# Attention outputs of seven quads turned through another ring of PSUM banks and divided on another engine

**Profiler page.** How to read it: one execution, slowest core, us unless ns; L and a number is a source line. 1 busy time by engine, 2 the same in 40 slices (tenths; PEclk the granted TensorE clock), 3 DMA queues, 4 the chain that set the end, 5 groups by cost and what they waited for, 6 DMA issues and landing times.

```text
span 515.1 us, 10408 instructions
## 1 busy us (share of the span) xinstructions
PE 492.9 (96%) x4170; PEld 228.3 (44%) x4170; DVE 448.2 (87%) x648; ACT 361.4 (70%) x698; POOL 72.8 (14%) x93
## 2 busy tenths in 40 slices
PE   7999999999889999999999999999999999998897
PEld 6454466665433333333333333333333333333576
DVE  5999979948989999999999999999999999922873
ACT  2817224456348888888888888888888888889531
POOL 4499800002300010001001000000000000000000
PEclk9999999999979999999999999999999999999999
DMA  8100000055200211002003003002000000000002
GB/s 207 52 3 2 6 3 2 1 208 174 109 1 20 67 49 38 2 24 62 3 3 83 3 3 83 3 1 70 17 1 3 2 2 3 1 3 0 1 20 63
DMA packets 14110, 17.97 MB, mean 35 GB/s; under 512 B 3599, under 2 KB 10174, under 8 KB 13550
## 3 DMA queue, kind: packets, MB, share of 16 engines
q1 hardware_dynamic: 13036, 16.58, 10.8%
q0 software_dynamic: 240, 0.46, 0.5%
q10 hardware_dynamic: 786, 0.27, 0.2%
HBM read 11.70 MB, written 5.24 MB: 33 GB/s over the span
## 4 chain that ended last, share of the span: by engine, by line
PE 86%; DVE 6%; ACT 4%; DMA 2%; SPq 1%; issue 1%; ACTq 0%
PE ps L1387 31%; PE ps L1438 26%; PE ps L1166 8%; PE ps L1176 7%; DVE mx L1037 4%; PE ps L1188 2%; PE ps L1405 2%; ACT gate L782 2%; PE ps L1153 2%; PE ps L1213 1%; PE ps L1199 1%; PE ps L1362 1%; PE ps L1224 1%; ACT acc L782 1%; DMA x<-in_L_attn_a_x 1%
## 5 line engine op out<-in xcount | busy, mean ns | idle before, releaser
L1037 DVE TENSOR_REDUCE mx<-ps 128x1 f32<-128x1024 f32 x256 | 311.9, 1224 | 13.3 <-PE ps L1387 10.7
L1387 PE MATMUL ps<-kt,qt 62*128 62x512 f32 x512 | 186.1, 449 | 4.5 <-DVE mx L1037 4.1
L1405 PE MATMUL ps<-qt,kt 64*128 64x512 f32 x512 | 183.9, 451 | 0.1
L782 ACT ACTIVATE acc<-ps 128x512 f32<-128x512 f32 x256 | 138.1, 602 | 26.7 <-PE ps L1405 21.6
L782 ACT ACTIVATE gate<-ps 128x512 f32<-128x512 f32 x256 | 138.2, 603 | 21.0 <-PE ps L1405 17.9
L1387 PEld LDWEIGHTS ps<-kt,qt 62*128 62x128 f32 x512 | 76.3, 186 | 102.0 <-DVE mx L1037 70.3
L1438 PE MATMUL ps<-gate,val 128*32 128x256 f32 (+1 forms) x976 | 81.3, 405 | 3.8 <-ACT gate L782 3.8
L1438 PE MATMUL ps<-acc,val 128*32 128x256 f32 (+1 forms) x976 | 80.5, 402 | 0.9 <-ACT acc L782 0.9
L1405 PEld LDWEIGHTS ps<-qt,kt 64*128 64x128 f32 x512 | 75.7, 186 | 11.4 <-ACT gate L782 5.1
L524 POOL TENSOR_TENSOR nm_s<-nm,nm_s 16x128 f32<-16x128 f32 x16 | 7.6, 475 | 251.3 <-ACT nm L759 251.3
L1438 PEld LDWEIGHTS ps<-gate,val 128*32 128x32 f32 x976 | 19.3, 108 | 47.4 <-issue 24.1
(11 more groups left out here) (189 smaller groups left out, 409.6 us busy)
## 6 DMA issues: line engine op xcount, KB each, us to landing
qt<-q_scr SPq DMA_DIRECT2D x64, 64.0 KB
kt<-k_scr SPq DMA_DIRECT2D x32, 128.0 KB
x<-in_L_attn_a_x SPq DMA_DIRECT2D x4, 256.0 KB, 5.5
q_scr<-attn SPq DMA_DIRECT2D x4, 256.0 KB, 2.3
k_scr<-attn SPq DMA_DIRECT2D x4, 256.0 KB, 2.5
q_scr<-gate SPq DMA_DIRECT2D x4, 256.0 KB, 2.1
k_scr<-gate SPq DMA_DIRECT2D x4, 256.0 KB, 2.5
qt<-nm_s SPq DMA_DIRECT2D x64, 4.0 KB
```

What stands on the lines that cost most here:

```text
L782: act.activation(pexp[step % NPB][:, j, :], bank(e_bank(slot)), ACT.Exp, scale=SCALE).then_inc(e_read, 1)
L1037: dve.tensor_reduce(mx[:, item % 2, at:at + 1], pair(lo), AX.X, ALU.max).then_inc(m_read, 1)
L1387: mm = pe.matmul(bank(m_banks(M_UNIT[u])[keys]), qt[r][rows, half, jj, c * P:(c + 1) * P], kt[r][rows, jj, keys, :], start=True, stop=True)
L1405: pe.matmul(bank(e_bank(slot)), kt[r][rows, jj, s // TC, s % TC * P:(s % TC + 1) * P], qt[r][rows, half, jj, :], start=True, stop=True).th ...
```

**Old kernel.**

| what | value |
|---|---|
| time, median of 3 runs | 517.49 us (517.01 to 519.97) |
| span of the profiled execution | 515.1 us |
| TensorE busy | 492.9 us, 96% |
| VectorE busy | 448.2 us, 87% |
| ScalarE busy | 361.4 us, 70% |
| GpSimd busy | 72.8 us, 14% |
| maxima of the units on VectorE (L1037) | 256, 311.9 us, 1224 ns each |
| exponentials on ScalarE (L782) | 512, 276.3 us, 602 and 603 ns each |
| division of the turned outputs on VectorE (L1047) | 16, 380 to 404 ns each |
| reciprocals of the row sums on VectorE (L1043) | 8, 347 to 349 ns each |
| copies of the output bank on ScalarE (L765) | 8, 577 to 597 ns each |

**Task.**

```
qkv = jnp.transpose((x @ qkv_w.T + qkv_b).reshape(B, S, H, 3 * hd), (2, 0, 3, 1))
q, k, v = jnp.split(qkv, 3, axis=2)
scores = jnp.einsum('hbds,hbdt->hbst', q, k) / jnp.sqrt(jnp.float32(hd))
w = jax.nn.softmax(scores, axis=-1)
attn = jnp.einsum('hbst,hbdt->hbsd', w, v)
attn = jnp.transpose(attn, (1, 3, 0, 2)).reshape(B, S, E)
return attn @ out_w.T + out_b
```

**Patch.** For the seven quads whose output is turned inside the attention stage, TensorE writes the transposes to a slot of the exponentials' ring; ScalarE copies them to a new SBUF tile `o_tok` ahead of the exponentials of the same step; VectorE takes the reciprocals from that tile, two units later than before (`RECIP_AFTER`); GpSimd does the two divisions per quad. The eighth quad keeps the old path, in a fixed pair of banks.

```diff
--- before.py
+++ after.py
@@ -73,6 +73,7 @@
 TURN_FIRST_AT = HT + 2
 TURN_MAX_STEP, TURN_MAX_AFTER = BT - LEAD // 2, 2
 TURN_O_AT = 2
+RECIP_AFTER = 2
 COPY_O_AFTER = 2
 HEADS = (2, 3, 0, 1)
 LAST_HEAD = 1
@@ -100,7 +101,7 @@
         for s in range(BT):
             u = HT * (hn + 1) + LEAD + 2 * s
             if s == TURN_O_AT and hn % 2 == 0 and hn:
-                turned_o[hn // 2 - 1] = next(m)
+                turned_o[hn // 2 - 1] = next(e)
             for at, j in enumerate(heads(hn, s)):
                 if (s, at) == (TURN_MAX_STEP, TURN_MAX_AFTER) and hn + 1 < NI:
                     turned_max[hn + 1] = next(e)
@@ -150,6 +151,8 @@
 def m_banks(slot):
     if slot < PAIRED:
         return EARLY_MBANKS[slot % 2]
+    if slot == M_TURN_O[NQ - 1]:
+        return MBANKS[1]
     return LEAD_MBANKS[slot - PAIRED] if slot < HT + LEAD else MBANKS[slot % 2]
 
 
@@ -252,6 +255,7 @@
         pexp = [b.rearrange("p k l -> p (k l)").rearrange("p (j c) -> p j c", j=QH) for b in pexp]
         o_sb = sb("o_sb", [P, CH])
         o_rc = sb("o_rc", [P, TC, QH, 2])
+        o_tok = sb("o_tok", [P, CH])
         attn = sb("attn", [P, NQ, HD, QH * BT])
 
         relu = gate_f[:, 0:NR * CH].rearrange("p (i c) -> p i c", i=NR)
@@ -317,7 +321,7 @@
         o_copied = sem("o_copied")
 
         m_mm, m_read, shift_high, shift_split = sem("m_mm"), sem("m_read"), sem("shift_high"), sem("shift_split")
-        attn_flat = sem("attn_flat")
+        attn_flat, o_turned, attn_ready = sem("attn_flat"), sem("o_turned"), sem("attn_ready")
         ao_biased, stored = sem("ao_biased"), sem("stored")
 
         x_src = x_d.rearrange("b (i p) d -> p (b i) d", p=P)
@@ -523,6 +527,16 @@
                 pool.wait_ge(e_read, E_TURN_MAX[hn] + 1)
                 pool.tensor_tensor(nm_s[:, 1, :], nm[:, :], nm_s[:, 0, :], ALU.subtract).then_inc(shift_split, 1)
 
+            def norm_o(n):
+
+                pool.wait_ge(rc_ready, n + 1)
+                o = o_tok[:, :].rearrange("p (c j f w) -> p c j f w", c=TC, j=QH, f=2)
+                dst = attn[:, n, :, :].rearrange("p d (j c) -> p c j d", j=QH)
+                for f in range(2):
+                    ins = pool.tensor_tensor(dst[:, TC * f:TC * (f + 1), :, :], o[:, :, :, f, 0:HD],
+                                             o_rc[:, :, :, f].unsqueeze(3).broadcast_to([P, TC, QH, HD]), ALU.mult)
+                ins.then_inc(attn_ready, 1)
+
             second_part(2, 0)
             second_part(2, 1)
             quad_v(0)
@@ -535,6 +549,8 @@
                     quad_v(n + 1)
                 if n < NCH:
                     bias_rows(n)
+                if n:
+                    norm_o(n - 1)
                 split_shift(2 * n + 1)
                 if n + 1 < NQ:
                     split_shift(2 * n + 2)
@@ -761,8 +777,14 @@
             def copy_o(n):
                 act.wait_ge(pv_mm, (n + 1) * 2 * BT)
                 if n:
-                    act.wait_ge(m_mm, M_TURN_O[n - 1] + 1)
+                    act.wait_ge(e_mm, M_TURN_O[n - 1] + 1)
                 act.activation(o_sb[:, :], bank(O_BANK), ACT.Copy).then_inc(o_copied, 1)
+
+            def take_o(n):
+                act.wait_ge(e_mm, M_TURN_O[n] + 1)
+                if n:
+                    act.wait_ge(attn_ready, n)
+                act.activation(o_tok[:, :], bank(e_bank(M_TURN_O[n])), ACT.Copy).then_inc(e_read, 1)
 
             negate(0)
             act.activation(warm[:, :], ident[:, 0:1], ACT.Exp)
@@ -774,6 +796,8 @@
                     step = hn * BT + s
                     if step >= NPB:
                         act.wait_ge(pv_mm, step - NPB + 1)
+                    if n and half == 0 and s == TURN_O_AT:
+                        take_o(n - 1)
                     for at, j in enumerate(heads(hn, s)):
                         if (s, at) == (TURN_MAX_STEP, TURN_MAX_AFTER) and hn + 1 < NI:
                             negate(hn + 1)
@@ -1036,9 +1060,18 @@
                 at = (2 * a + jj) * TC + c
                 dve.tensor_reduce(mx[:, item % 2, at:at + 1], pair(lo), AX.X, ALU.max).then_inc(m_read, 1)
 
-            def norm_o(n):
+            def recip_o(n):
+
+                dve.wait_ge(e_read, M_TURN_O[n] + 1)
+                if n:
+                    dve.wait_ge(attn_ready, n)
+                o = o_tok[:, :].rearrange("p (c j f w) -> p c j f w", c=TC, j=QH, f=2)
+                dve.reciprocal(o_rc[:, :, :, :], o[:, :, :, :, HD]).then_inc(rc_ready, 1)
+
+            def last_norm_o(n):
 
                 dve.wait_ge(m_mm, M_TURN_O[n] + 1)
+                dve.wait_ge(attn_ready, n)
                 o = bank(m_banks(M_TURN_O[n])[0]).rearrange("p (c j f w) -> p c j f w", c=TC, j=QH, f=2)
                 dve.reciprocal(o_rc[:, :, :, :], o[:, :, :, :, HD]).then_inc(rc_ready, 1)
                 dve.wait_ge(rc_ready, n + 1)
@@ -1094,16 +1127,16 @@
             norm(2, 3)
             for u in range(2, NU):
                 n, at = divmod(u, 2 * HT)
-                if at == HT + LEAD + 2 * TURN_O_AT and n:
-                    norm_o(n - 1)
+                if at == HT + LEAD + 2 * TURN_O_AT + RECIP_AFTER and n:
+                    recip_o(n - 1)
                 unit_max(u)
-            dve.wait_ge(m_read, M_TURN_O[NQ - 2] + 1)
+            dve.wait_ge(attn_ready, NQ - 1)
             for c, quads in ((0, range(GQ)), (1, range(GQ)), (2, range(GQ - 1)), (3, range(GQ - 1))):
                 flatten(c, quads)
             projected(0)
             projected(1)
             norm(3, 0)
-            norm_o(NQ - 1)
+            last_norm_o(NQ - 1)
 
             dve.wait_ge(m_read, M_TURN_O[NQ - 1] + 1)
             flatten(2, [GQ - 1])
@@ -1416,11 +1449,15 @@
 
                 slot = M_TURN_O[n]
                 pe.wait_ge(o_copied, n + 1)
-                pe.wait_ge(m_read, slot - 1)
+                if n + 1 < NQ:
+                    e_free(slot)
+                    to, done = bank(e_bank(slot)), e_mm
+                else:
+                    pe.wait_ge(m_read, slot)
+                    to, done = bank(m_banks(slot)[0]), m_mm
                 for t in range(TC):
-                    mm = pe.transpose(bank(m_banks(slot)[0])[:, t * P:(t + 1) * P], o_sb[:, t * P:(t + 1) * P],
-                                      ident[:, :])
-                mm.then_inc(m_mm, 1)
+                    mm = pe.transpose(to[:, t * P:(t + 1) * P], o_sb[:, t * P:(t + 1) * P], ident[:, :])
+                mm.then_inc(done, 1)
 
             def pv(step, lo_q, hi_q):
```

**Predicted.** The prediction took TensorE to set the attention stage's pace, VectorE just behind. Seven turns' waits of 0.19 us, 1.3 us in all, came off 517.5 us, with the other moves absorbed: 516.2 us, range 515.0 to 517.8.

**Outcome.** About level: a run takes 0.39% less time than it did.

The kernel after takes 516.1 us (median of 20 runs, 514.15 to 518.25) against 517.58 us for the kernel before (median of 20 runs, 516.02 to 519.97). The ratio of the times is 0.9961, 95% interval 0.9948 to 0.9975: 0.39% faster, which is 2.0 us of 517.58 (1.3 to 2.7). A few executions fall in a slower state; they count in the medians but not in the ratios. The kernels of the experiments are compared with runs of the kernel before that were timed beside them (median 517.77 us for the first three, 517.9 us for the last).

A forecast was written before the change was run, and what follows sets the result against it.

The forecast's parts named there:

- What bounds the stage: Attention half step, 1.23 us: TensorE sets the pace with its matmuls, VectorE's maximum of 1.22 us is just behind.
- The size of the wait: At each of seven turns TensorE idles 0.19 us after its transposes; removing that saves 7 x 0.19 = 1.3 us.
- The divisions on VectorE cost nothing before: Behind each turn, VectorE's 0.99 us of reciprocal and divisions does not show; half steps are 1.23 us again.
- ScalarE absorbs its new copy: On ScalarE before the exponentials at 194.53: the new copy, 0.60 us, fits 1.06 us of idle time.
- The way to 520 us: ScalarE's copy not absorbed: exponentials up to 0.4 us late net of the gain, 7 times; slower overall: 4%.
- The later reciprocal just passes: On VectorE two units later: 0.35 us should just pass, as TensorE needs a pair about 0.4 us after its maximum.
- GpSimd has the time for the divisions: On GpSimd after the reciprocal: the divisions have several us until its next small job at 203.43.

The follow-up runs named there:

- the first three: Kernel after with the turn's wait put back, 517.84 us; kernel before without VectorE's divisions for seven quads, 518.03 us; kernel after with divisions back on VectorE, 519.37 us.
- the last: Against the kernel before, only the turned output's slot moved to the exponentials' ring, VectorE still dividing: 515.63 us, ratio 0.9969 (0.9949 to 0.9988).

**Why the prediction was right, and where a term was too small.**

The change made the kernel 0.39% faster (ratio 0.9961, 0.9948 to 0.9975), 2.0 us. The main cause: before, the turned output sat in one of the two pairs of PSUM banks through which the units go (the score tiles of which VectorE takes the maxima), so after each of seven turns TensorE waited for the maximum of the unit before the turn; with the turned output in the exponentials' ring of banks it does not. The step from the first of the four transposes to the next score matmul fell from 0.85 to 0.59 us at every turn. With that wait alone put back into the kernel after, the step was 0.85 us again and the kernel took 517.84 us, ratio to the kernel before 1.0008 (0.9989 to 1.0026). With the slot alone changed and neither ScalarE nor GpSimd helping, six quads (from the first turn to the seventh) took 1.43 us less than before, with the whole change 1.66 us less.

- **What bounds the stage.** The prediction said that TensorE sets the 1.23 us of a half step (the score and value matmuls between one unit and the next) and VectorE is just behind. Right: with VectorE's divisions left out of the kernel before, six quads took 248.52 us against 248.53, and VectorE idled instead.
- **The size of the wait.** The prediction took 0.19 us a turn, the idle time that the profile gives for TensorE ahead of the next score matmul, 1.3 us in all. This is the term that was too small: 0.26 to 0.27 us a turn, 1.85 us in all. It took the 0.66 us that the profile shows for the four transposes for the time that they hold TensorE, but with nothing to wait for the next matmul starts 0.59 us after the first of them. The idle time counts from the modelled end of the last transpose, and hides the difference; over the whole profile it fell by 1.4 us (4.1 to 2.7) where the steps fell by 1.85. The Trainium skill, "Perfetto Trace Analysis", section "Tensor Engine Instruction (MATMUL, LD_WEIGHTS)", says that the end of a TensorE instruction in a trace is estimated and not observed; the rows here agree, with 0.66 us shown and 0.59 us from start to start. The prediction named 516.2 us, and 516.1 us came out, inside its range of 515.0 to 517.8. That the two are so close is in part luck: by the ratio the change is worth 2.0 us, 0.7 us more than was said, and the interval (1.3 to 2.7) just takes in the 1.3.
- **The divisions on VectorE cost nothing before.** Right, and shown by leaving them out of the kernel before: ratio 1.0001 (0.9985 to 1.0018).
- **ScalarE absorbs its new copy.** Right. At the first turn the copy began at 193.73 and took 0.60 us, the exponentials followed without a gap, and ScalarE had 0.20 us of idle time again before those of the next step (196.62). The way to 520 us that the prediction named, exponentials coming late, did not happen.
- **The later reciprocal just passes.** Right, with more room than was said. VectorE may be about 0.4 us late before TensorE waits for a pair of banks. The reciprocal lasts 0.34 us in the profile, but the maximum behind it took 1.16 us from 197.00 and so ended at 198.16; behind the maximum that ended at 196.81 it would have ended at 196.81 + 1.22 = 198.03. That is a delay of 0.13 us, and TensorE's half steps stayed at 1.23 us.
- **GpSimd has the time for the divisions.** Right: they took 0.80 us from 197.16, and GpSimd's next small job came after 203. What the prediction did not see is what this move is for. At the reciprocal's new place the divisions don't fit on VectorE: with them there, they made the next maximum 0.76 us late, TensorE was held 0.35 us a quad, the gain was more than lost, and the kernel took 519.37 us, ratio 1.0029 (1.001 to 1.0048). At the old place, right behind the turn, they fit: with the slot alone changed the step at the turn was 0.59 us, and only one half step behind each turn was 1.26 us instead of 1.23. So the ScalarE copy, the later reciprocal and GpSimd hang together and pay among themselves 0.04 us a quad; the slot pays the rest. The Trainium skill, "Trainium Kernel Development and Optimization", section "Key Constraints", has it that GpSimd can't access PSUM; no run here tries it, but by that rule the divisions can go there only after such a copy.

The Trainium skill, "Perfetto Trace Analysis", section "Matmuls", asks that independent matmul groups rotate through different banks, so that reading one overlaps the next group's matmuls. This case is a measure of what a broken rotation costs: one foreign slot among two pairs, 0.265 us each time.

**What to carry to other kernels.**

A short job that is put into a rotation of two buffers makes its successor wait for the reader of its predecessor; put it in a rotation whose readers are ahead at that moment, and ask of each engine's work whether it stood in idle time before taking it off. Price a wait on TensorE from start to start of the instructions on both sides of it, and compare that with the same step where nothing waits; the idle time in the profile's rows was too small here, 0.19 us for 0.26. When work is moved to a denser place, compare how much later the next instruction ends with the margin until its buffer is asked for: here the margin was about 0.4 us, a delay of 0.76 us did not fit and one of 0.13 us did.

**What the runs showed of the hardware.**

- Neighbouring rows on VectorE overlapped more than I had expected. A reciprocal (0.34 us) and two divisions (0.65 us) delayed the end of the next maximum by 0.76 us, not 0.99, and a reciprocal alone by 0.13 us; two divisions of 0.43 us each on GpSimd took 0.80 us together.
- GpSimd's two divisions from SBUF ran beside VectorE's maxima at no cost to these: the five maxima behind the reciprocal, the first of which ran beside them, took 6.04 us together, and 6.00 us in the kernel with the slot alone changed, where GpSimd has no divisions. The Trainium skill, "GPSIMD Engine Reference", section "1. Specifications", limits contention between the two engines to VectorE instructions with two SBUF inputs or in a two-port mode; VectorE's maxima read one input, from PSUM, and the trace agrees.
- One division of 128x128 elements took 0.427 to 0.437 us on GpSimd from SBUF, 0.380 to 0.404 us on VectorE from PSUM in the kernel before, and 0.392 to 0.434 us on VectorE from SBUF with the divisions put back there, so that GpSimd was hardly slower at this size.
